# TensorE signals finished edge products and count batches from a drain instead of from the last matmul

**Trace summary.** The page is one execution under the profiler, slowest core; times in us unless marked ns, Lnnn a source line. Parts: engine busy times, 40 slices in busy tenths (PEclk is TensorE's granted clock), DMA queues, the critical chain, the costliest instruction groups (busy, mean ns, idle before and its releaser), DMA issues. The chain is left out here.

```text
span 9060.6 us, 160268 instructions
## 1 busy us (share of the span) xinstructions
PE 5651.1 (62%) x57275; PEld 4787.2 (53%) x57275; DVE 4635.9 (51%) x6183; ACT 2093.6 (23%) x5280; POOL 4150.0 (46%) x3983
## 2 busy tenths in 40 slices
PE   2145445444454454454454444577899999999997
PEld 2023333333333333333333333366899999999997
DVE  2157767667676676677676676488301111101113
ACT  0023334333343333343343333000000000000001
POOL 4776666666666666666666666444100111001111
PEclk7566666665666666666666666556899999999998
DMA  4146666566566556666665665644799999899997
GB/s 110 44 114 192 195 205 190 188 204 196 186 194 214 184 188 208 194 191 198 199 193 185 205 195 185 177 156 146 284 380 365 382 382 383 349 381 364 383 381 264
DMA packets 952327, 2113.90 MB, mean 233 GB/s; under 512 B 666096, under 2 KB 756166, under 8 KB 857278
## 3 DMA queue, kind: packets, MB, share of 16 engines
q1 hardware_dynamic: 792888, 1844.91, 55.0%
q0 software_dynamic: 137664, 259.86, 12.0%
q10 hardware_dynamic: 21696, 8.08, 0.5%
HBM read 1457.70 MB, written 654.73 MB: 233 GB/s over the span
## 5 line engine op out<-in xcount | busy, mean ns | idle before, releaser
L659 POOL DMA_INDIRECT arena<-b_tab,arena x3125 | 3220.1, 1030 | 1824.0 <-issue 955.6
L1310 DVE TENSOR_TENSOR edge_area<-psum,arena 128x1024 bf16<-128x1024 f32 x2368 | 2481.2, 1089 | 260.7 <-PE psum L801 249.6
L1064 ACT CAST arena<-psum 128x392 bf16<-128x392 f32 x4736 | 1921.0, 505 | 2582.4 <-PE psum L801 2499.9
L936 PE MATMUL psum<-arena 128*128 128x192 bf16 x29008 | 2448.3, 246 | 31.3 <-DMA arena<-adj 23.2
L936 PEld LDWEIGHTS psum<-arena 128*128 128x128 bf16 x29008 | 2402.6, 98 | 40.1 <-issue 36.9
L784 PE MATMUL psum<-w_edge,arena 96*128 96x288 f32 x1250 | 640.5, 606 | 2439.1 <-DVE arena L1301 2439.0
L784 PEld LDWEIGHTS psum<-w_edge,arena 96*128 96x128 f32 x1250 | 260.5, 260 | 2516.7 <-issue 2516.6
L801 PE MATMUL psum<-edge_area 64*128 64x98 bf16 x18944 | 1243.3, 247 | 469.9 <-ACT arena L1064 461.8
L721 POOL DMA_INDIRECT arena<-a_carry,a_carried x196 | 185.1, 945 | 2402.4 <-DVE arena L1496 1373.7
L801 PEld LDWEIGHTS psum<-edge_area 64*128 64x128 bf16 x18944 | 800.3, 113 | 723.8 <-issue 706.9
L1462 DVE TENSOR_REDUCE arena<-psum 128x64 f32<-128x192 f32 x296 | 104.1, 352 | 1699.1 <-PE psum L936 1112.9
(11 more groups left out here) (249 smaller groups left out, 3860.1 us busy)
## 6 DMA issues: line engine op xcount, KB each, us to landing
arena<-adj SPq DMA_DIRECT2D x592, 1568.0 KB, 8.8
adj<-arena SPq DMA_DIRECT2D x148, 3136.0 KB, 16.0
q_tab<-arena SPq DMA_DIRECT2D x312, 480.0 KB, 3.4
edge_area<-q_tab SPq DMA_DIRECT2D x117, 768.0 KB, 21.4
arena<-in_edge_t_steps SPq DMA_DIRECT2D x312, 192.0 KB
over_area<-q_tab SPq DMA_DIRECT2D x78, 768.0 KB, 21.2
arena<-b_tab,arena POOLq DMA_INDIRECT x3125
over_area<-m_cont SPq DMA_DIRECT2D x196, 48.0 KB
```

Of the source, the lines that this page charges most:

```text
L659: nc.gpsimd.indirect_dma_start(rows[:, us, k, S - 1 - s, :], None, b_tab[:, :], bass.IndirectOffsetOnAxis(ap=index[:, us, 1 - k, s:s + 1], ...
L936: one = mm(psum[:, h, 0:3 * F], ring[:, r, n, :], xs[l][:, k, :], start=(k == 0 and not own), stop=(k == NB - 1))
L1064: copy(stage[:, h2, h, :, column:column + BATCH], psum[:, 2 + 2 * b + h, 0:BATCH * NB].rearrange("p (e n) -> p n e", n=NB)).then_inc(kept, 1)
L1310: one = V.tensor_tensor(to[:, d, :, :], over(lanes, [P, HOT, n], 1), over(code, [P, HOT, n], 2), ALU.is_equal)
```

**Starting point.**

- median of three runs: 9058.87 us (9056.22 to 9063.28)
- profiled execution: 9062.3 us, its span 9060.6 us
- TensorE matmuls (PE): 5651.1 us busy, 62%
- TensorE weight loads (PEld): 4787.2 us, 53%
- VectorE (DVE): 4635.9 us, 51%
- ScalarE (ACT): 2093.6 us, 23%
- GpSimd (POOL): 4150.0 us, 46%
- mean granted TensorE clock: 0.72

**Reference program.**

```
# layer 0
all_feat = concatenate([x[dst], x[src], edge_attr, u_per_node[dst]], axis=-1)
msg = relu(all_feat @ W1 + b1)
agg = segment_sum(msg, dst, num_segments=12500)
x = layernorm(x + relu(concatenate([x, agg, u_per_node], axis=-1) @ W2 + b2))
# layer 1: twice a convolution and a batch norm
def conv(x, W, b, We, be, bias):
    h = x @ W + b
    return relu(segment_sum(h[src] + (edge_attr @ We + be), dst) + h) + bias
h = batchnorm(conv(x, W1, b1, We1, be1, bias1))
h = batchnorm(conv(h, W2, b2, We2, be2, bias2))
x = layernorm(x + h)
```

**Modification.** The two places in the gather stage where TensorE signals lose the signal from their last matmul. A drain of TensorE, an instruction that ends when the matmuls before it have, follows instead and raises the same semaphore by the same count. Matmuls, waits and order are as before.

```
@@ before_add
                 mm(psum[:, half, 2 * W0:5 * W0], eat[:, us, 1 - k, 0, :], w_edge[:, :], start=True, stop=True)
-                mm(psum[:, half, 0:2 * W0], eat[0:2 * C, us, 1 - k, 1, :], w_edge[0:2 * C, W0:3 * W0], start=True, stop=True)\
-                    .then_inc(pre_done, 1)
+                mm(psum[:, half, 0:2 * W0], eat[0:2 * C, us, 1 - k, 1, :], w_edge[0:2 * C, W0:3 * W0], start=True, stop=True)
+                pe.drain().then_inc(pre_done, 1)
@@ build_batches
                         for e in range(BATCH):
                             for h in range(2):
                                 at = slice(h * HALF, (h + 1) * HALF)
-                                one = mm(psum[:, bank + h, e * NB:(e + 1) * NB], hot_lo[at, d, b * BATCH + e, :],
-                                         hot_hi[at, d, b * BATCH + e, :], start=True, stop=True)
-                        one.then_inc(built, 1)
+                                mm(psum[:, bank + h, e * NB:(e + 1) * NB], hot_lo[at, d, b * BATCH + e, :],
+                                   hot_hi[at, d, b * BATCH + e, :], start=True, stop=True)
+                        pe.drain().then_inc(built, 1)
```

**Forecast.** VectorE was taken as mostly full in the gather stage, with TensorE's latency from add to built limiting the waiting steps. 233 steps x 0.4 us gave 93 us, left at 80 after DMA waits and low-slack steps: 9,140 us, range 9,060 to 9,260.

**Effect.** The kernel now needs 5.6% more time.

With the drains the kernel takes 9569.99 us (median of 8 runs, 9567.49 to 9572.99) against 9061.07 us for the kernel before in the same comparison: a ratio of 1.0562, 95% interval 1.0551 to 1.0574, so 509 us slower. The prediction was 9,140 us, with a range to 9,260 us.

What follows compares the result with a forecast made beforehand.

Steps and rivals of the forecast that it cites:

- VectorE and its waits for TensorE bound the stage, and drains can only lengthen them: Gather stage: VectorE mostly full, stopped by window loads and 13 short TensorE waits of about 1 us; slowdown chance 0.72.
- A drain costs 0.13 us, three make 0.4 us a loop: Loop from VectorE's add to its next codes: drains behind product, first batch and second batch, estimated 0.13 us each.
- 233 steps wait, as 13 of 33 did, and others come in only by a little: Of 592 gather steps building batches, 233 wait for built, at 0.4 us each 93 us; some low-slack steps join.
- What falls before a DMA wait is taken up: Steps ending in a q_tab window-load wait absorb part of the 93 us; with low-slack steps set against, 80 us remain.
- Late signals: Follow-up theory on gather-stage drains: late signals, not TensorE's pauses, cost the time; restoring early signals gives about 9,060 us.

**Why the prediction was wrong.**

**The cause of what was measured.** A drain makes TensorE stand until its last matmul is out, and this costs twice. First by the length of the pauses: VectorE writes its next one-hot codes only when TensorE has done an edge product and two count batches, and in the steps where it already waited for them the drains lengthened the loop from VectorE's add to its next codes from 3.21 to 4.37 us. Second by the clock: the pauses kept TensorE at 1.2 GHz in the steps that turn a window, where it had come up to 2.4 GHz, and the mean granted clock of the gather stage fell from 0.62 to 0.51. In the three steps of a cycle behind such a turn VectorE had next to no wait for TensorE (0.12 us) and now waited 3.8 us. Per cycle of 16 steps, in the two timelines:

| | us per cycle | over 37 cycles |
|---|---|---|
| five steps at the low clock before and after: pauses alone | +5.75 | +213 |
| three steps behind a turn: the clock, and pauses | +10.75 | +398 |
| the first step of a cycle | +1.90 | +70 |
| given back in three steps that end in DMA waits | -4.44 | -164 |

That the clock is a cause of its own is shown by a kernel with drains only behind the batches of the five steps with a turn, 740 of the 2,993. Its clock fell to 0.53 and it took 9352.88 us, 289 us more than without drains. From the start of a step's second turn to the end of the next two batches it has no drain, and yet this stretch took 4.37 us instead of 2.67 us on average, because its matmuls ran at 1.2 GHz (the turn in it took 2.02 us every time, and 1.11 us where it ran at 2.4 GHz before). These 1.70 us a step are 5.1 of the 7.17 us that its three steps behind a turn lost per cycle.

With all drains the same stretch took 5.54 us, so the drains in it add 1.17 us to the 1.70 of the clock. Of the 3.58 us that each of these three steps lost, the clock has then between 1.7 and 2.4 us. Over 37 cycles that is an estimate of 190 to 270 us for the clock, against 340 to 420 us for the length of the pauses (213 in the five steps, the rest in the three), before the 164 us that are given back and without the 70 us of the first step, which no run divides. So both parts are large, and in the kernel with all drains the pauses' own length is, by this estimate, the larger. Winning the clock back would be the direct test, and it didn't succeed: with extra matmuls in two places the kernel with all drains took 9659.29 and 9670.43 us, each with a stop of TensorE at the start of the cycle of its own.

**Step by step.**

- *VectorE and its waits for TensorE bound the stage, and drains can only lengthen them.* Right, and the direction with it: the wait for `built` rose from 249.6 to 1005.8 us.
- *A drain costs 0.13 us, three make 0.4 us a loop.* Wrong, by nearly three: they make 1.16 us. With a drain behind the fp32 product alone the loop took 3.82 us, 0.61 us more than without. The two behind the batches add 0.55 us, about 0.5 of it by the one between the batches, and the one behind the second about 0.05. The estimate came from 0.17 us of issue between weight loads and 0.16 us from matmul to VectorE, neither of which is a pipeline that has to run empty and fill again. What the rows did show was the first batch of eight matmuls beginning (3018.67) before the product's last matmul had ended (3019.66): this overlap is what the drain takes. The Trainium skill, "TensorE: Matmul & The Clock Gate", step 5 of "Step-by-step: what each phase is for", says that the drain of one matmul overlaps the fill of the next, and that an isolated one can't hide it. The traces agree: contiguous matmuls before, pauses of 0.32 to 0.43 us behind each drain after.
- *233 steps wait, as 13 of 33 did, and others come in only by a little.* This was the step that missed most. Even at the measured price the 233 steps make 270 us. The steps behind a turn and the first step of a cycle had little wait and were left out, and they lost 398 and 70 us. The slack behind a turn stood on the high clock, in rows that could be read: the first turn took 1.99 us and the second 1.11 us, and the mean clock of a stretch of 20 us was 0.50 in some and 0.67 in others. The prediction has no term for the clock.
- *What falls before a DMA wait is taken up.* Right in kind. It was set at 13 us, with the steps of little slack set against it; the steps that end in these waits gave back 164 us. The long waits for a window load are also fewer than the two or so per cycle that it read: 39 in the whole span, one a cycle.
- *Late signals.* Not part of the sum, and rightly so: with the drains kept and the signals back on the matmuls the kernel took 9565.89 us.

The Trainium skill tells of the second cost in another kernel, in "TensorE: Matmul & The Clock Gate", section "A second HAM failure mode: psum-queue depth-cycling": TensorE idles briefly between its groups of matmuls so often that its clock goes back and forth between the two levels, and throughput is lost between bursts. The traces here agree that short pauses between groups go with the lower clock (0.62 without the drains' pauses, 0.51 with them). They differ in one point: with all drains the clock of this stage hardly swung but stayed low, with both turns at 1.2 GHz in all 175 turning steps of 35 cycles.

**What to carry to other kernels.**

Before adding anything that makes TensorE run empty, read two things from its timeline: where matmuls of different groups overlap now, since a drain takes that overlap (about 0.5 us between two short bf16 batches, 0.61 us between an fp32 product and a batch here), and whether the same instruction appears in two durations, 1.11 and 1.99 us. The second means that slack seen beside the faster one stands on the higher clock, and may go with it. Leave the signal on the last matmul: here it came no later than that of a drain, and without the pause.

**What the runs showed of the hardware that was not expected.**

- The signal of a drain comes about 0.05 us later than that of the last matmul (steps of 7.01 and 6.96 us); the pause behind it, not the signal, has the price.
- One drain behind each product left the mean clock at 0.59 (0.62 before); four behind the batches of each turning step brought it to 0.53.
- Matmuls put in to keep TensorE busy raised its clock unreliably: with 22 of them ahead of each product of a turning step, 26 of 105 steps behind a turn ran wholly at 2.4 GHz in the kernel with drains.
- With the drains and 110 matmuls more in a cycle, TensorE stood for 3.9 to 7.2 us without instructions at the start of each cycle; with 60 fp32 matmuls more the stop remained. In both runs the queue that carries instructions was busy through the whole loop (367 and 368 packets in the span). With the drains alone it moved 51 packets, with the 110 matmuls alone 52, and there was no such stop: the loop's instructions were fetched again in every cycle only with both.
